# A macaron layer on eight cores: FFN bias, squares, weight loads and two of three LayerNorm transposes moved

### Which function is being tuned?

```python
def ffn(h):                       # W: 1024 x 1024, b: 1024, low-rank part of rank 4
    Wl = up_aux @ (lora_up @ (lora_down @ down_aux))
    return h @ W.T + b + h @ Wl.T

def attn(h):                      # 16 query heads, 4 key/value heads, width 64
    q, k, v = short_conv(h @ Wq.T), short_conv(h @ Wk.T), short_conv(h @ Wv.T)   # 4 taps
    beta, g = sigmoid(h @ Wbeta.T + b_beta), silu(h @ Wgate.T)
    gk = -exp(A_log) * softplus(h @ Wgk.T + dt_bias)
    q, k = l2norm(q), l2norm(k)
    for t in range(8192):         # gated delta rule, per head
        S = S * exp(gk[t])
        S = S + beta[t] * outer(k[t], v[t] - k[t] @ S)
        o[t] = (q[t] @ S) / 8
    return (rmsnorm(o) * g) @ Wproj.T

x = x + 0.5 * ffn(layernorm(x))   # LayerNorm 1
x = x + attn(layernorm(x))        # LayerNorm 2
x = x + 0.5 * ffn(layernorm(x))   # LayerNorm 3
```

### Which lines change?

Five things are done together. The bias matmul goes; POOL instead adds half the bias to the tile of x ahead of the first FFN (into a buffer `xb`, from which the first residual is taken) and to the finished tile ahead of the store, which now comes a period later. The squares of the output are written to one tile `o2` for both halves, and the sums over them are taken by 16 matmuls instead of 32. The weights are laid out by partition in memory and all issued without waits on the building of `wf`; the first tile of x is loaded right after the FFN weight, and the 48 diagonal blocks `dg` are made by DVE instead of POOL. The transposes of LayerNorms 1 and 3 are DMA transposes from `hb` to `hT`, issued by SyncE, in place of eight TensorE transposes and an ACT copy each. The order of the remaining work on each engine stays.

```diff
     def token_major(kind, n, act_T, w, nh):
         b = open_group(kind, n)
-        if kind[0] == "f":
-            e.matmul(out=D[b][:, :], lhsT=ones[:, :], rhs=brow[:, nh * 512:(nh + 1) * 512], start=True, stop=False)
...
     def ssq_out(s):
-        for c in range(2):
-            for b in range(8):
-                out = SB[c * 64:(c + 1) * 64, 384 + 2 * b:386 + 2 * b]
-                e.matmul(out=out, lhsT=q2[s % 2][:, b, c * 64:(c + 1) * 64], rhs=sel2[:, :],
-                         start=True, stop=False)
-                i = e.matmul(out=out, lhsT=o2[c][:, b * 64:(b + 1) * 64], rhs=sel2[:, :],
-                             start=False, stop=True)
+        for b in range(8):
+            out = SB[:, 384 + 2 * b:386 + 2 * b]
+            e.matmul(out=out, lhsT=q2[s % 2][:, b, :], rhs=sel2[:, :], start=True, stop=False)
+            i = e.matmul(out=out, lhsT=o2[:, b, :], rhs=sel2[:, :], start=False, stop=True)
...
# PE, in the period
-                if live(n1):
-                    e.wait_ge(s_z, upto(a))
-                    e.wait_ge(s_hb["1"], upto(n1))
-                    transposes("1", n1)
...
                 if live(n1):
-                    e.wait_ge(s_hT["1"], upto(n1))
+                    e.wait_ge(s_hT["1"], 16 * upto(n1))
                     token_major("f10", n1, hT["1"], wf, 0)
...
-                if live(w):
-                    e.wait_ge(s_hT["3"], upto(w - 1))
-                    e.wait_ge(s_kvt, upto(a))
-                    e.wait_ge(s_hb["3"], upto(w))
-                    transposes("3", w)
...
                 if live(w):
-                    e.wait_ge(s_hT["3"], upto(w))
+                    e.wait_ge(s_hT["3"], 16 * upto(w))
                     token_major("f20", w, hT["3"], wf, 0)
...
# DVE, in the period
+                if p == -1:
+                    for t in range(48):
+                        e.tensor_scalar(out=dg[:, t * 128:(t + 1) * 128], in0=ident[:, :], scalar1=cw[:, t:t + 1],
+                                        scalar2=None, op0=Alu.mult)
+                    e.drain().then_inc(s_dg, 1)
...
                 if live(n1):
                     e.wait_ge(s_hb["1"], upto(n1))
-                    residual("f10", n1, 0)
+                    e.wait_ge(s_xb, upto(n1))
+                    first_residual("f10", n1, 0)
...
# ACT, in the period
-                if live(n1):
-                    evict_hT("1", n1)
...
-                if live(w):
-                    evict_hT("3", w)
...
# POOL
+            for name, dst, done in [("wbgT", wbg, ldkv), ("wkvT", wkv, ldkv), ("wqT", wq, ldq), ("wgT", wg, ldg),
+                                    ("wpT", wp, ldp)]:
+                e.dma_start(out=dst[:, :], in_=dr[name][:, :]).then_inc(done, 16)
...
+            def add_bias_in(n):
+
+                e.wait_ge(ldx[n % XB], 16 * (n // XB + 1))
+                e.wait_ge(s_x1, upto(n - 1))
+                e.tensor_tensor(out=xb[:, :], in0=xr[n % XB][:, :], in1=brow[:, :], op=Alu.add).then_inc(s_xb, 1)
...
             for p in PERIODS:
                 a, n1, q, s, w = p, p + 1, p - 1, p - 2, p - 3
+                if live(n1) and n1 > 0:
+                    add_bias_in(n1)
+                if live(w - 1):
+                    e.wait_ge(s_x3, upto(w - 1))
+                    e.tensor_tensor(out=xr[(w - 1) % XB][:, :], in0=xr[(w - 1) % XB][:, :], in1=brow[:, :],
+                                    op=Alu.add).then_inc(s_xo, 1)
...
# SyncE
+            e.dma_start(out=xr[0][:, :], in_=dr["x"][0:TL, :]).then_inc(ldx[0], 16)
...
+            for p in PERIODS:
+                n1, w, n = p + 1, p - 3, p - 4 + XB
+                if live(n1):
+                    e.wait_ge(s_hb["1"], upto(n1))
+                    if live(n1 - 1):
+                        e.wait_ge(s_dfull[bank_of("f11", n1 - 1)], nth("f11", n1 - 1) + 1)
+                    e.dma_start_transpose(out=hT["1"][:, :, :], in_=hb["1"][:, :]).then_inc(s_hT["1"], 16)
+                if live(w - 1):
+                    e.wait_ge(s_xo, w)
+                    e.dma_start(out=out_d[(w - 1) * TL:w * TL, :], in_=xr[(w - 1) % XB][:, :]).then_inc(
+                        stored[(w - 1) % XB], 16)
+                if n >= XB and live(n):
+                    e.wait_ge(stored[n % XB], 16 * (n // XB))
+                    e.dma_start(out=xr[n % XB][:, :], in_=dr["x"][n * TL:(n + 1) * TL, :]).then_inc(ldx[n % XB], 16)
+                if live(w):
+                    e.wait_ge(s_hb["3"], upto(w))
+                    if live(w - 1):
+                        e.wait_ge(s_dfull[bank_of("f21", w - 1)], nth("f21", w - 1) + 1)
+                    e.dma_start_transpose(out=hT["3"][:, :, :], in_=hb["3"][:, :]).then_inc(s_hT["3"], 16)
```

More of the change, by code:

```diff
@@ L57, in host_constants, with by_partition @@
     return m
+def by_partition(w):
+    return np.ascontiguousarray(w.reshape(8, 128, -1).transpose(1, 0, 2).reshape(128, -1))
 def host_layout(inputs, core):
@@ L64, in host_layout @@
     m["x"] = np.ascontiguousarray(g["L0_attn_x"][core])
[L65 to L70, removed]
+    m["wqT"] = by_partition(g["L0_attn_Wq"][perm].T)
+    m["wgT"] = by_partition(g["L0_attn_Wgate"][perm].T)
+    m["wpT"] = by_partition(g["L0_attn_Wproj"].T[perm])
+    m["wkvT"] = by_partition(np.concatenate([g["L0_attn_Wk"], g["L0_attn_Wv"]], axis=0).T)
+    m["wbgT"] = by_partition(np.concatenate([g["L0_attn_Wgk"][KV_RP], g["L0_attn_Wbeta"][KV_RP]], axis=0).T)
     row = np.concatenate([g["L0_attn_dt_bias"][KV_RP], g["L0_attn_b_beta"][KV_RP], g["L0_attn_A_log"][KV_RP]])
     m["bgrow"] = np.ascontiguousarray(np.tile(row[None, :], (128, 1)))
-    m["ffn_b"] = np.ascontiguousarray(g["L0_ffn_b"][None, :])
+    m["ffn_b"] = np.ascontiguousarray(np.tile(g["L0_ffn_b"][None, :], (128, 1)))
     m["ffn_WT"] = np.ascontiguousarray(g["L0_ffn_W"].T)
@@ L93, in din @@
         dr[name] = nc.dram_tensor(name, shape, dtype, kind="ExternalInput").ap()
-    for n, s in [("x", [T, C]), ("wqT", [C, C]), ("wgT", [C, C]), ("wpT", [C, C]), ("wkvT", [C, 512]),
-                 ("wbgT", [C, 8]), ("bgrow", [128, 12]), ("ffn_b", [1, C]), ("ffn_WT", [C, C]),
+    for n, s in [("x", [T, C]), ("wqT", [128, 8 * C]), ("wgT", [128, 8 * C]), ("wpT", [128, 8 * C]),
+                 ("wkvT", [128, 8 * 512]), ("wbgT", [128, 64]), ("bgrow", [128, 12]), ("ffn_b", [128, C]), ("ffn_WT", [C, C]),
                  ("lora_downT", [100, 4]), ("down_aux", [100, C]), ("lora_upT", [4, 50]), ("up_auxT", [50, C]),
@@ L140, in build_program @@
         bgrow = sb("bgrow_s", [128, 12], F32)
-        brow32 = sb("brow32", [1, C], F32)
-        brow = sb("brow", [1, C], BF16)
-        ones = sb("ones", [1, 128], BF16)
+        brow = sb("brow", [128, C], F32)
+        xb = sb("xb", [128, C], F32)
         cw = sb("cw_s", [128, 48], F32)
@@ L196, in build_program @@
         Sdec = sb("Sdec", [128, 2, 64], F32)
-        o2 = [sb(f"o2_{i}", [128, 512], BF16) for i in range(2)]
+        o2 = sb("o2", [128, 8, 128], BF16)
         tg = sb("tg", [128, 8, 128], BF16)
@@ L201, in build_program @@
         og = sb("og", [128, 8, 128], BF16)
-        ldlora, ldkv, ldq, ldg, ldp, ldc, ldm = [
-            sem(n) for n in ("ldlora", "ldkv", "ldq", "ldg", "ldp", "ldc", "ldm")]
+        ldlora, ldkv, ldq, ldg, ldp, ldc, ldm, ldb = [
+            sem(n) for n in ("ldlora", "ldkv", "ldq", "ldg", "ldp", "ldc", "ldm", "ldb")]
         ldwf = [sem(f"ldwf{i}") for i in range(8)]
@@ L207, in build_program @@
         stored = [sem(f"stored{i}") for i in range(XB)]
-        s_init, s_negA, s_lt, s_ltps, s_wf, s_dwps, s_dg, s_bias = [
-            sem(n) for n in ("s_init", "s_negA", "s_lt", "s_ltps", "s_wf", "s_dwps", "s_dg", "s_bias")]
+        s_init, s_negA, s_lt, s_ltps, s_wf, s_dwps, s_dg, s_xb, s_xo = [
+            sem(n) for n in ("s_init", "s_negA", "s_lt", "s_ltps", "s_wf", "s_dwps", "s_dg", "s_xb", "s_xo")]
         s_mv = {k: sem("s_mv" + k) for k in "123"}
@@ L216, in build_program @@
         s_dfree = [sem("s_dfree0"), sem("s_dfree1")]
-        s_x1, s_x2, s_x3 = [sem(n) for n in ("s_x1", "s_x2", "s_x3")]
+        s_x1, s_x3 = [sem(n) for n in ("s_x1", "s_x3")]
         s_bg, s_z, s_zact, s_gk, s_R, s_beta = [sem(n) for n in ("s_bg", "s_z", "s_zact", "s_gk", "s_R", "s_beta")]
@@ L235, in live @@
             return 0 <= n < NT
-        PERIODS = range(-1, NT + 3)
+        PERIODS = range(-1, NT + 4)
         DENSE = [("kv", 0), ("q0", 0), ("wp0", -3), ("ckv", 0), ("wp1", -3), ("q1", 0), ("cq0", 0), ("f10", 1),
@@ L255, in build_program @@
         lt3, lt5 = qt[0][0:4, :, :], qt[1][0:50, :, :]
-        NLDC = 6
+        NLDC = 5
         WFB = [D[0], D[1], O[0], O[1]] * 4
-        stage = [xr[i][:, :] for i in range(XB)] + [wg[:, i * 2048:(i + 1) * 2048].bitcast(F32) for i in range(2)]
+        stage = [xb[:, :]] + [xr[i][:, :] for i in range(1, XB)] + [dg[:, i * 2048:(i + 1) * 2048].bitcast(F32) for i in range(2)]
         def rp(ap):
@@ L300, in token_major @@
```

(49 more changed lines are left out.)

### Where does the old version spend its time?

How to read it: one execution, slowest core, us unless ns; L and a number is a source line. 1 busy time by engine, 2 the same in 40 slices (tenths; PEclk the granted TensorE clock), 3 DMA queues, 4 the chain that set the end, 5 groups by cost and what they waited for, 6 DMA issues and landing times.

```text
span 2394.2 us, 91341 instructions; the slowest of 8 cores (2381.2 to 2394.2 us)
## 1 busy us (share of the span) xinstructions
PE 2249.7 (94%) x34324; PEld 1578.6 (66%) x34324; DVE 1357.6 (57%) x2972; ACT 1157.1 (48%) x2114; POOL 1260.6 (53%) x3004
## 2 busy tenths in 40 slices
PE   1389999999999999999999999999999999999996
PEld 0277677667667776766766776667677667767762
DVE  2045656565665656556565665556556565665653
ACT  0155455454555545455554545555455555555541
POOL 5155555555555555555555555655555565555551
PEclk9999999999999999999999999999999999999998
DMA  8400011001101100110110011011011101101000
GB/s 184 71 2 20 20 38 38 32 25 38 38 20 38 38 29 29 38 38 20 37 38 29 29 38 37 21 38 38 20 38 38 37 20 38 38 20 38 29 20 27
DMA packets 27166, 85.03 MB, mean 36 GB/s; under 512 B 5083, under 2 KB 6107, under 8 KB 26738
## 3 DMA queue, kind: packets, MB, share of 16 engines
q1 hardware_dynamic: 21170, 71.52, 8.4%
q0 software_dynamic: 5568, 7.67, 2.2%
HBM read 53.28 MB, written 33.55 MB: 36 GB/s over the span
## 4 chain that ended last, share of the span: by engine, by line
PE 77%; issue 7%; DVE 6%; ACT 5%; ACTq 2%; POOL 2%; DMA 0%; DVEq 0%; POOLq 0%; SPq 0%
PE D L299 25%; PE D L308 21%; PE D L317 6%; PE TR L324 4%; PE D L297 3%; DVE qt L691 3%; PE PP L373 2%; PE PP L388 2%; ACT hT L797 2%; PE O L425 2%; PE PP L377 2%; DVE gate L645 2%; PE SB L448 1%; ACTq L905 1%; PE SB L417 1%
## 5 line engine op out<-in xcount | busy, mean ns | idle before, releaser
L299 PE MATMUL D<-wf,hT 128*128 128x512 bf16 x2048 | 493.1, 384 | 0.0
L792 ACT ACTIVATE hb<-xr,rs 128x1024 bf16<-128x1024 f32 x192 | 238.3, 1241 | 285.6 <-POOL rs L947 285.3
L640 DVE TENSOR_TENSOR xr<-xr,D 128x512 f32<-128x512 f32 x384 | 260.7, 679 | 179.1 <-PE D L299 178.9
L299 PEld LDWEIGHTS D<-wf,hT 128*128 128x128 bf16 x2048 | 180.8, 98 | 244.5 <-issue 66.1
L308 PE MATMUL D<-hT,wg 128*128 128x128 bf16 x4096 | 249.6, 219 | 22.8 <-DVE gate L645 22.4
L993 POOL TENSOR_TENSOR Sdec<-S,dec 128x128 f32<-128x128 f32 x64 | 25.6, 401 | 459.3 <-DVE S L666 459.3
L308 PEld LDWEIGHTS D<-hT,wg 128*128 128x128 bf16 x4096 | 229.8, 98 | 56.8 <-issue 51.1
L826 ACT ACTIVATE EE<-PP 128x512 bf16<-128x512 f32 x256 | 152.8, 597 | 210.4 <-PE PP L377 190.2
L308 PE MATMUL D<-hT,wq 128*128 128x128 bf16 x4096 | 252.3, 220 | 0.0
L299 PE MATMUL D<-wp,og 128*128 128x512 bf16 x1024 | 244.5, 382 | 0.0
L308 PEld LDWEIGHTS D<-hT,wq 128*128 128x128 bf16 x4096 | 233.5, 98 | 2.6
(11 more groups left out here) (167 smaller groups left out, 4711.5 us busy)
## 6 DMA issues: line engine op xcount, KB each, us to landing
xr<-x SPq DMA_DIRECT2D x64, 512.0 KB, 3.8
out<-xr SPq DMA_DIRECT2D x64, 512.0 KB, 2.7
xr<-ffn_WT SPq DMA_DIRECT2D x6, 512.0 KB, 10.6
wq<-wqT POOLq DMA_DIRECT2D x1, 2048.0 KB, 37.5
wg<-wgT POOLq DMA_DIRECT2D x1, 2048.0 KB, 17.8
wp<-wpT POOLq DMA_DIRECT2D x1, 2048.0 KB, 28.6
wg<-ffn_WT SPq DMA_DIRECT2D x2, 512.0 KB, 14.2
wkv<-wkvT POOLq DMA_DIRECT2D x1, 1024.0 KB, 27.5
```

Source lines behind the costliest of these rows:

```text
L299: i = e.matmul(out=D[b][:, :], lhsT=act_T[:, cb, :], rhs=w[:, cb * C + nh * 512: cb * C + (nh + 1) * 512], start=(cb == 0 and kind[0] != " ...
L640: e.tensor_tensor(out=half, in0=half, in1=D[b][:, :], op=Alu.add).then_inc(s_dfree[b], 1)
L792: e.activation(out=hb[k][:, :], in_=xr[n % XB][:, :], func=Act.Identity, scale=rs[k][:, 1:2], bias=rs[k][:, 2:3]).then_inc(s_hb[k], 1)
```

### How long did it take before?

| what | value |
|---|---|
| profiled execution, its time | 2395.75 us |
| span of its slowest core (core 4) | 2394.2 us |
| spans of the eight cores | 2381.2 to 2394.2 us |
| PE (matmul) busy | 2249.7 us, 94% |
| DVE busy | 1357.6 us, 57% |
| ACT busy | 1157.1 us, 48% |
| POOL busy | 1260.6 us, 53% |
| share of PE in the chain that ended last | 77% |
| mean DMA rate over the span | 36 GB/s |
| load of one tile of x (512 KB), median from issue to landing | 3.8 us |

### What was expected?

The prediction took TensorE, busy 94% of the span, to bound the kernel in the steady periods. From 2397 us it took 150 (steady periods) and 45 (start) and added 3 (end): about 2205 us, range 2160 to 2480.

### Did it help?

New time over old: 0.9334, so faster.

The changed kernel takes 2235.6 us (median of 4 runs, 2233.78 to 2236.99) against 2395.28 us for the kernel before on the same chip (4 runs, 2392.55 to 2397.34): ratio 0.9334, 95% interval 0.9317 to 0.935, about 160 us less. The forecast was 2205 us, range 2160 to 2480.

A forecast was written before the change was run, and what follows sets the result against it.

The forecast's parts named there:

- The steady term: TensorE's queue in the steady periods: 2.6 us less a period, 166 us over 64, counted as 150 us.
- slow DMA transposes: First and third `hb`: 12 us a transpose, waits of 4.6 + 6 us a period, about 2870 us; slower 0.28.
- the start: TensorE's wait for the first normalized tile: x loaded early lets it begin 40 to 50 us sooner, 45 taken.
- The end: Before the last store: the bias additions moved to POOL cost about 3 us.

### Why was the prediction right, and where it was not?

**Main cause: TensorE's queue set the period, and the change shortened that queue.** A period went from 34.75 to 32.44 us, which over 63 periods is 145.5 of the 161.5 us between the two profiled cores. Each of three parts put back alone made the changed kernel slower: the transposes on TensorE and ACT 1.20 us a period (2312.39 us), the bias matmuls 1.05 us although POOL was then busy for 54% of the span instead of 69% (2299.15 and 2304.3 us), the 32 matmuls over squares 0.65 us (2274.84 us).

**The steady term was right, from two errors that cancel.** The forecast counted 2.6 us a period out of TensorE's queue, 166 us in all, and took 16 us off for waits on other engines, 0.25 us a period: 150 us, where 145.5 came. By the rows of one period, the transposes freed 0.90 us and the squares 0.53. The bias matmuls freed more than the 1.2 counted: 0.32 us each until the next matmul starts, and at three of the four places 0.10 us more in the gap ahead (the start of a convolution to the start of the FFN group: 1.01 us before, 0.91 us after, besides the bias matmul itself), 1.57 in all. Of these 3.0 us, new waits took back 0.6: between 200 and 2100 us TensorE waited 20.0 us before for DVE to empty the PSUM bank of the gate projection, and after 44.9 us for that and 10.1 us for POOL's power for the scale of the output, which is 0.37 us a period against 0.96 with the small waits. That leaves 2.4, and 2.31 was measured. So the forecast had 0.4 us too little freed and 0.35 us too little waiting; that the two cancel is luck.

**The parts do not add up to the whole.** Put back singly they cost 1.20 + 1.05 + 0.65 = 2.90 us, together 2.31. The transposes show one reason: with the squares and the bias matmuls out, TensorE comes to the third transposes 1.3 us sooner in a period, and must then wait 0.8 us a period for ACT to empty the PSUM tile that they share with the key/value transposes. Before the change this wait was 1.9 us in the whole run.

**The risk that was named, slow DMA transposes, did not come.** They were expected to fit "closely" into the 7.4 and 6 us between the end of a normalized tile and its first matmul; against it stood a transpose of 12 us, a time that no row gave. They land 3.0 us after their issue (median of 128), and TensorE waited 1.0 us for them in 1900. The second window had shrunk to 4.1 us, though (1209.94, the end of the normalized tile, to 1214.05), and 1 us of it is left. Counted from the start of the output projection in the same period, the tile ends 0.6 us later than before, and TensorE needs it 1.6 us sooner, since work has left the queue ahead of it. The forecast had taken off only the 0.45 us of the transposes themselves. The Trainium skill ("DMA: Bandwidth & Descriptors", section "Latency and other measured facts") gives 261 GB/s for a DMA transpose with a non-contiguous middle dimension and 350 to 400 GB/s for a contiguous one, an estimate of 0.7 to 1.0 us for these 256 KB. The trace has no time of the data alone; its 3.0 us runs from issue to landing.

**The step that failed is the start: 45 us were counted, 14.5 came.** The forecast said that TensorE idled until 90.53 us because x landed late behind the weights. It had not: the first statistics on x began at 31.61 us. What held the start was POOL, which computes the scale of the LayerNorm: it made the 48 diagonal blocks until 48.66, stood for 9.60 us in a drain, an instruction between dependent steps of an engine, that ended once the query weight, POOL's own load, had landed (57.3), issued its last two weights at 58.3 and 59.2, and stood for 27.55 us in the next drain, from 60.4 to 87.96; the last weight landed at 87.8. Loading x earlier could gain nothing there. By the traces, what gained 14.5 us is that POOL now issues all weights by 20 us, so that the last one lands at 71.7, 16 us sooner; no run puts the old order or the old layout of the weights back. Whatever was freed next met the same end (a mask here is one of six small constant tiles that POOL waits for):

| kernel | last weight lands, us | what stood until then | first FFN matmul, us |
|---|---|---|---|
| before | 87.8 | POOL's drain | 92.91 |
| changed | 71.7 | the last mask (70.4), then the drain | 78.47 |
| the six mask loads issued first | 77.2 | the drain | 83.61 |
| masks first, a power operation on POOL ahead of the loads | 77.2 | the drain | 83.41 |
| masks first, semaphores instead of POOL's drains in the first two periods | 78.3 | the first transpose (79.1) | 79.32 |
| the same, 4 MB of weights and 2 MB of x issued later | 72.5 | the first transpose (73.05) | 73.31 |
| the same, those weights issued only after the first transpose has landed | 79.6 (query weight 47.2) | the first transpose (48.3) | 48.48 |

The last line shows it: with no weights in flight beside it but the key/value weight (landed at 35.9) and the query weight, the first transpose lands at 48.3 and the kernel takes 2213.46 us, 22 us less than the changed one (10.24 us go again into a wait for the second transpose; the same loads issued earlier, with all else alike, made it 2229.2 us). Why a transpose issued 5 us ahead of two weights lands after them, as in the line above, is open.

**The end** was counted at 3 us longer and came out 1.5 us shorter. POOL's last addition does stand there, 2.34 us, and from TensorE's last matmul to the end it takes 2.8 us longer than before; but counted from the `wbg` matmul of the last tile, which runs once a period, the last matmul of all comes 4.3 us sooner.

### What carries over to other kernels?

When one engine is 94% busy with a queue in fixed order, price a change by start-to-start gaps in that queue, then look at which other engine's result will now be late; a part's worth depends on which other parts are in. Before crediting an earlier load with the wait of the first compute, follow that wait step by step: here the data was there at 31.6 us of a wait that ended at 90.5, and a drain, a mask and a small DMA stood in turn behind the bulk loads. Try holding back bulk loads that are not needed at once until the first small transfer on the critical path has landed; here that took 16 us off (2229.2 to 2213.46 us).

### What did the runs show of the hardware that was not expected?

- A drain on POOL came back only when POOL's own weight loads in flight had landed: 9.60 and 27.55 us of idle time before the change, 49.35 us with the mask loads issued first, 49.83 us with a power operation ahead of the loads as well. Each time the next step ran within 1 us of the landing. With semaphores between the same steps the next one followed 0.4 us after the first began. SyncE's transfers do not hold a drain up so: before the change the first six tiles of x had landed by 46.0 us, ahead of both drains, and in the steady loop after it, with a DMA transpose in flight from 1197.92 us, POOL's steps with drains between them stood idle for at most 0.16 us.
- In the changed kernel, small transfers and DMA transposes that were in flight beside POOL's weight loads were late. The last mask (0.5 KB), issued 2 us ahead of these loads, took 54.6 us instead of the 10.1 of the kernel before, and 3.7 us when the masks were issued first of all; the first transpose took 48.0, 41.5 and 17.2 us instead of 3.0 and landed 0.5 to 1.1 us after the last weight in flight, once after weights that were issued 5 us behind it. The kernel before did not show this: its six tiles of x, issued beside POOL's key/value and query weights, took 11.5 to 19.5 us, and the query weight landed at 57.3; five tiles of x in the changed kernel took 49.4 to 52.8 us. The change also laid the weights out anew (1088 packets in POOL's queue instead of 5568) and issued all of them at once; which of the two holds the small transfers up no run tells. The Trainium skill ("DMA: Bandwidth & Descriptors", section "Queues, rings and completion order") says that each DMA engine takes turns between queues by whole packets, and that a completion count is written only after that engine's earlier writes, across its queues. Either could make a small transfer late; no run here tells the two apart.
- With the 128 transposes the DMA packets rose from 27166 to 157978, 139370 of them under 512 B (22819 and 4202 with the transposes put back on TensorE), and DMA's mean rate from 36 to 53 GB/s. The load of a tile kept its landing time by the median, 3.8 us, and the store went from 2.7 to 3.1 us.
